# Graph network on one core: a rebuilt opening, eight edge tiles as a batch, three aggregates summed on TensorE

## The chip, the cores and the metric

One core of a Trainium2 chip. The time is that of one execution on the device, in microseconds. The engines (TensorE, VectorE, ScalarE, GpSimd, SyncE) each run their own instruction list in order and wait for each other by semaphores.

## The reference

x is 50000 x 128, float32; src and dst are 12500 edges, sorted by dst.

```
h   = relu(layernorm(x))
h   = h + segment_sum(h[src], dst)
h   = elu(relu(h @ w1 + b1) @ w2 + b2)          # 128 -> 512 -> 512
h2  = h + segment_sum(h[src], dst)
out = x + relu(h2 @ w3 + b3) @ w4 + b4          # 512 -> 512 -> 128
```

## The kernel before

Nodes go in 98 tiles of 512, edges in 98 tiles of 128. A value that enters a matmul is split into a high part (a rounded copy, ScalarE) and a low part (the difference), and each product is three matmuls (`PARTS`), 512 columns each. Products with the 0/1 matrices of the edges take two.

**Main loop.** Step i computes, chunk by chunk (c = 0 to 3, 128 of the 512 features), layer 1 of node tile i + 1, layer 2 of tile i, layer 3 of tile i - 1 (its product with w3, stored as a row of `z_table`), and layer 4 of earlier chunks (`step` in each engine's program, `node_loop`). A second phase, the tail, then corrects the rows of nodes that receive edges, from `z_table`. The order on every engine is written out by hand in these `step` functions.

**First aggregation.** For an edge tile GpSimd gathers rows of x by src (L791), VectorE takes their statistics (L1199 to L1205), GpSimd the power -0.5 (L798), VectorE the bias (L1210), ScalarE h and its high part (L967, L971), VectorE the low part (L1216). TensorE multiplies with the matrix of equal keys (L1397, L1398; VectorE compares the keys, L1194, with a row loaded by SyncE, L633), which sums edges of one dst within the tile. ScalarE copies the sum and GpSimd adds it by an indirect DMA to `agg_table` in DRAM (L806), which was zeroed before. Node tile n loads its 512 rows of that table (L683), when the edge tiles up to n + 2 are scattered.

**From aggregate to layer 1.** GpSimd adds h (L873), VectorE transposes 32x32 blocks (L1262), SyncE stores the tile (L693, four transfers) and loads it feature-major (L699), ScalarE and VectorE split it (L1002, L1267), TensorE does layer 1 (L1370). h itself is normalized like an edge row: statistics (L1240 to L1250), power (L867), bias (L1256), ScalarE (L994).

**Opening.** dst and src are loaded (L620, L622), turned by TensorE, made into tables by VectorE (L1097 to L1142), which also check the order of the edges: `general_case` is 0 when the edges come in order and not too far from their nodes, and the general branches are skipped. Then four edge tiles go one after the other (`for o in range(E0)` on each engine), and between them ScalarE and VectorE split the weights (`split_w`, `low_w`). The node loop starts at step -4, without matmuls in its first steps, so that the last of them normalize and aggregate tiles 0 and 1. Edge tiles from 4 on are handled in the steps, tile i + 7 in step i. ScalarE's queue loads the weights and zeroes the first eight and the last blocks of `agg_table`.

## Time and profile before

| | us |
|---|---|
| median of 3 runs | 3148.04 (3147.49 to 3148.80) |
| profiled execution | 3146.8 |
| its span | 3145.1 |
| TensorE busy (matmul) | 3043.8, 97% |
| VectorE busy | 2150.3, 68% |
| ScalarE busy | 2142.8, 68% |
| GpSimd busy | 1471.0, 47% |
| mean granted TensorE clock | 0.994 |

Busy shares are of the whole span. A view of stretches gives one row for each (start:end, length, then busy us and, in brackets, the number of instructions for PE, PEld, DVE, ACT, POOL, then the granted clock as a share of 2.4 GHz, the share of time that the DMA engines are busy, and GB/s). PE is TensorE's matmuls, PEld its weight loads, DVE VectorE, ACT ScalarE, POOL GpSimd, SPq and ACTq the queues of SyncE and ScalarE. A timeline row has start, duration, engine, line, operation, output and input, count, and in square brackets how long the engine stood idle before and for whom; a matmul's end is modelled, so the distance of starts is what it costs. The chain of waits is followed back from the last instruction and names at each moment what held the end.

### The profile page before, as it was taken

To read this page: it belongs to the slowest core of one execution; us is meant where nothing else is said; L and a number is where in the kernel's file an instruction comes from. 1 tells how busy PE (TensorE), PEld (TensorE's weight loads), DVE (VectorE), ACT (ScalarE), POOL (GpSimd) and SP (SyncE) were. 2 spreads that over 40 slices of the span, in tenths; PEclk is the share of its full clock that TensorE was granted. 3 is DMA by queue.
4 is the path that set the end of the run, shared out by engine and by line. 5 is a ranking of instruction groups with operands and counts; after the bars stand their busy time and mean duration, and the time that the engine had idled before them with its cause. 6 is when DMAs were issued, how large, how long until landed. Compare 5 with 4: busy or idle time off the path is not lost.

```text
span 3145.1 us, 54368 instructions
## 1 busy us (share of the span) xinstructions
PE 3043.8 (97%) x14319; PEld 2522.7 (80%) x14319; DVE 2150.3 (68%) x4558; ACT 2142.8 (68%) x3830; POOL 1471.0 (47%) x1294
## 2 busy tenths in 40 slices
PE   1899999999999999999999999999999999998998
PEld 1788888888888888888888888888888888886997
DVE  4566666766666666666666666667666666656887
ACT  2677777777777777777777777777777777763433
POOL 3334444444444444444444444444444444325776
PEclk9999999999999999999999999999999999998999
DMA  4245444544455444554445544455444554438886
GB/s 146 70 119 135 127 127 130 143 137 126 126 134 143 134 126 125 138 143 131 127 126 138 143 128 128 127 140 142 126 129 127 133 131 117 109 86 270 261 259 192
DMA packets 460329, 440.20 MB, mean 140 GB/s; under 512 B 39274, under 2 KB 341376, under 8 KB 460250
## 3 DMA queue, kind: packets, MB, share of 16 engines
q1 hardware_dynamic: 416580, 356.84, 40.7%
q0 software_dynamic: 39200, 76.39, 9.8%
q10 hardware_dynamic: 4470, 6.10, 0.6%
q8 instruction: 28, 0.46, 0.1%
q14 instruction: 51, 0.42, 0.0%
HBM read 215.00 MB, written 224.89 MB: 140 GB/s over the span
## 4 chain that ended last, share of the span: by engine, by line
PE 90%; POOL 3%; issue 3%; DMA 2%; DVE 1%; ACTq 0%; ACT 0%; SPq 0%; DVEq 0%; POOLq 0%
PE bank L1431 34%; PE bank L1419 34%; PE bank L1370 10%; PE bank L1440 8%; PE bank L1448 1%; POOL out L461 1%; DMA out<-x_res,out_all 1%; PE bank L607 1%; POOL z_out L446 1%; PE bank L597 1%; PE bank L1398 0%; DMA agg_table<-e_sum,rep_all 0%; DMA z_table<-z_out 0%; DMA z_out<-z_table,from_all 0%; DMA nat_i<-in_src 0%
## 5 line engine op out<-in xcount | busy, mean ns | idle before, releaser
L878 POOL TENSOR_TENSOR h_lo<-h,h_hi 128x512 fp32r<-128x512 f32 x392 | 507.8, 1295 | 1442.1 <-ACT h_hi L1025 1442.1
L1419 PE MATMUL bank<-a_hi,w_lo 128*128 128x512 f32 x1568 | 617.4, 394 | 0.0
L1431 PE MATMUL bank<-h_hi,w_lo 128*128 128x512 f32 x1568 | 616.8, 393 | 0.0
L1419 PE MATMUL bank<-a_hi,w_hi 128*128 128x512 f32 x1568 | 613.1, 391 | 0.9 <-DVE h L1287 0.9
L1419 PE MATMUL bank<-a_lo,w_hi 128*128 128x512 f32 x1568 | 613.6, 391 | 0.0
L1431 PE MATMUL bank<-h_lo,w_hi 128*128 128x512 f32 x1568 | 612.8, 391 | 0.0
L1431 PE MATMUL bank<-h_hi,w_hi 128*128 128x512 f32 x1568 | 611.2, 390 | 0.0
L1020 ACT ACTIVATE ex<-ex 128x512 f32<-128x512 f32 x392 | 247.8, 632 | 323.7 <-DVE ex L1280 323.7
L1025 ACT ACTIVATE h_hi<-h 128x512 fp32r<-128x512 f32 x392 | 248.1, 633 | 299.2 <-DVE h L1287 299.2
L1287 DVE SCALAR_TENSOR_TENSOR h<-ex,bank 128x512 f32<-128x512 f32 x392 | 269.3, 687 | 207.1 <-ACT ex L1020 206.2
L1280 DVE TENSOR_SCALAR ex<-bank 128x512 f32<-128x512 f32 x392 | 270.6, 690 | 180.1 <-ACT bank L1015 180.1
L1298 DVE TENSOR_TENSOR a_lo<-bank,a_hi 128x512 fp32r<-128x512 f32 x392 | 268.4, 685 | 136.3 <-ACT a_hi L1034 136.3
L1419 PEld LDWEIGHTS bank<-a_lo,w_hi 128*128 128x128 f32 x1568 | 295.0, 188 | 68.2
L1431 PEld LDWEIGHTS bank<-h_lo,w_hi 128*128 128x128 f32 x1568 | 294.3, 188 | 67.9
L1419 PEld LDWEIGHTS bank<-a_hi,w_hi 128*128 128x128 f32 x1568 | 295.1, 188 | 65.2 <-DVE h L1287 1.4
L1431 PEld LDWEIGHTS bank<-h_hi,w_hi 128*128 128x128 f32 x1568 | 294.5, 188 | 63.7
L1419 PEld LDWEIGHTS bank<-a_hi,w_lo 128*128 128x128 f32 x1568 | 295.0, 188 | 62.7
L1431 PEld LDWEIGHTS bank<-h_hi,w_lo 128*128 128x128 f32 x1568 | 294.6, 188 | 61.7
L1273 DVE TENSOR_TENSOR a_lo<-bank,a_hi 128x512 fp32r<-128x512 f32 x392 | 269.2, 687 | 70.2 <-ACT a_hi L1011 66.4
L1015 ACT ACTIVATE bank<-bank,b_cols 128x512 f32<-128x512 f32 x392 | 259.5, 662 | 71.8 <-PE bank L1419 62.5
L1293 DVE STREAM_TRANSPOSE z_out<-bank 128x512 f32<-128x512 f32 x392 | 280.4, 715 | 10.6 <-PE bank L1431 6.1
L1029 ACT ACTIVATE bank<-bank,b_cols 128x512 f32<-128x512 f32 x392 | 257.8, 658 | 16.8 <-DVE z_out L1293 3.6
(167 smaller groups left out, 5666.0 us busy)
## 6 DMA issues: line engine op xcount, KB each, us to landing
z_table<-z_out SPq DMA_DIRECT2D x390, 256.0 KB, 4.2
own_table<-own SPq DMA_DIRECT2D x96, 320.0 KB, 2.2
x_in<-in_x SPq DMA_DIRECT2D x98, 256.0 KB, 4.5
agg_in<-agg_table SPq DMA_DIRECT2D x98, 256.0 KB, 3.7
hT_table<-h SPq DMA_DIRECT2D x392, 64.0 KB, 2.3
hT<-hT_table SPq DMA_DIRECT2D x98, 256.0 KB, 2.6
x_res<-in_x SPq DMA_DIRECT2D x98, 256.0 KB, 4.0
out<-x_res SPq DMA_DIRECT2D x98, 256.0 KB, 2.1
```

The lines of the kernel that those rows point to most:

```text
L878: pool.tensor_tensor(h2_lo[:, q, c, :], h2[:, c % 2, :], h2_hi[:, q, c, :].bitcast(F32), ALU.subtract)\
L1015: act.activation(Y[c % 2][:, :], Y[c % 2][:, :], ACT.Identity, bias=b2_col[:, c:c + 1])\
L1029: act.activation(ZB(n, k)[:, :], ZB(n, k)[:, :], ACT.Relu, bias=b3_col[:, k:k + 1]).then_inc(r3_ready, 1)
L1273: dve.tensor_tensor(a1_lo[:, q, c, :], L1B(n, c)[:, :], a1_hi[:, q, c, :].bitcast(F32), ALU.subtract)\
L1280: dve.tensor_scalar(ex2[:, c % 2, :], Y[c % 2][:, :], 0.0, None, ALU.min).then_inc(min2_ready, 1)
L1287: dve.scalar_tensor_tensor(h2[:, c % 2, :], ex2[:, c % 2, :], -1.0, Y[c % 2][:, :], ALU.add, ALU.max)\
L1293: dve.transpose(z_out[:, q, :].rearrange("p (g k a) -> p g k a", k=KC, a=Q)[:, :, k, :], ZB(n, k)[:, :].rearrange("p (g a) -> p g a", a=Q) ...
L1298: dve.tensor_tensor(a3_lo[:, k % 2, :], ZB(n, k)[:, :], a3_hi[:, k % 2, :].bitcast(F32), ALU.subtract)\
L1370: last = pe.matmul(ps, left(a, k), right(b, k), start=(k == 0 and m == 0), stop=(k == ks - 1 and m == 2))
L1419: last = pe.matmul(Y[c % 2][:, :], W[2][a][:, k * H + c * P:k * H + (c + 1) * P], A1[b][:, q, k, :], start=(k == 0 and m == 0), stop=(k == ...
L1431: last = pe.matmul(ZB(n, c)[:, :], W[3][a][:, k * H + c * P:k * H + (c + 1) * P], H2[b][:, q, k, :], start=(k == 0 and m == 0), stop=(k == ...
L1440: last = pe.matmul(OB[:, :], W[4][a][:, k * D:(k + 1) * D], A3[b][:, k % 2, :], start=(k == 0 and m == 0), stop=(k == KC - 1 and m == 2))
```

## The change

- Four edge tiles one by one become eight as a batch of two groups of four (`E0 = 8`): GpSimd issues eight gathers, each group's statistics, power, bias, h, high and low part are one pass each. One VectorE pass compares all eight tiles' keys (`batch_index`), a second one the keys of neighbouring tiles, so that TensorE sums a dst over a tile and its successor, and the first edge of each dst gets the whole sum. GpSimd writes these rows without addition (`batch_scatter`), in no order among themselves.
- The aggregates of node tiles 0, 1 and 2 (`DIRECT = 3`) don't pass through DRAM: TensorE turns h into a bank (`turn_h0`) and adds the edge rows of the first 3, 4 and 5 edge tiles by 0/1 matrices of nodes against keys (`node_index`, `direct_sum`); VectorE copies the bank to the feature-major tile (`direct`). Block transpose, store and reload are left out for them.
- The node loop starts at step 0; what the steps before it did is written out ahead. Edge tiles from 8 on are handled in the steps, tile i + 8 in step i.
- dst is loaded by SyncE, src by ScalarE's queue; the first two tiles of x before the key rows are stored; w1 and w2 on ScalarE's queue, w3, w4, the constants and the zeroing (12 blocks in two parts, the last blocks at the end) on SyncE's. The low parts of w2 and w3 are made by GpSimd, those of w1 and w4 by VectorE; each weight has a semaphore of its own.
- Order check and output rows are the same computations (`order_check`, `order_result`, `out_rows`), in between the new parts.

```diff
-    E0, LAG = 4, 2
-    FIRST, LOOP0 = -4, 6
+    E0, LAG = 8, 2
+    DIRECT = 3
+    FIRST, LOOP0 = 0, 6
     LEAD = 4
-    ZERO_FIRST = 2 * LEAD
+    ZERO_FIRST, ZERO_HALF = 12, 6
...
+        b_x, b_h, b_row, b_sum = flat(ex2[:, :, :]), flat(h2[:, :, :]), flat(agg_in[:, :, :]), flat(own[:, :, :])
+        b_hi, b_lo = flat(h2_hi[:, 1, :, :]), flat(h2_lo[:, 1, :, :])
+        b_eq = [flat(a3_hi[:, :, :]), flat(a3_lo[:, :, :])]
+        nodes_i, nodes_f = hT[:, :].bitcast(I32), oT[:, :]
+        n_eq = [[h2_hi[:, 0, t, :] for t in range(3)], [h2_lo[:, 0, t, :] for t in range(4)],
+                [a1_hi[:, 1, 2, :], a1_hi[:, 1, 3, :], a1_lo[:, 1, 2, :], a1_lo[:, 1, 3, :], h2_hi[:, 0, 3, :]]]
...
+            load_ends(sp, 0, dst)
             for n in range(2):
                 sp.dma_start(x_in[:, n, :], node_rows(x, n)).then_inc(x_loaded[n], 16)
+            sp.wait_ge(setup, 4)
+            sp.dma_start(key_rows.rearrange("(t c) -> t c", c=P), nat[0:TE4, 0, :]).then_inc(rows_stored, 16)
             sp.wait_ge(rows_stored, 16)
+            sp.dma_start(b_row, key_rows[None, 0:E0 * P].broadcast_to([P, E0 * P])).then_inc(b_rows, 16)
+            def zero_rows(first, end, k):
+                sp.dma_start(agg_table[first * ROWS:end * ROWS, :].rearrange("(p r j) f -> p r (j f)", p=P, j=SUB),
+                             zeros[:, None, :].broadcast_to([P, end - first, ROWS])).then_inc(agg_zeroed[k], 16)
+            sp.wait_ge(pool_const, 3)
+            load_w(sp, 3, w3)
+            zero_rows(0, ZERO_HALF, 0)
...
+            sp.wait_ge(h0_ready, 1)
+            sp.dma_start(x_in[:, 0, :], node_rows(x, 2)).then_inc(x_loaded[0], 16)
+            zero_rows(ZERO_HALF, ZERO_FIRST, 1)
+            load_w(sp, 4, w4)
+            sp.dma_start(b34_row[:, 0:H], b3[None, :].broadcast_to([P, H])).then_inc(consts_loaded, 16)
+            sp.dma_start(b34_row[:, H:W], b4[None, :].broadcast_to([P, D])).then_inc(consts_loaded, 16)
+            zero_rows(ZERO_LATE, SUM_ROWS // ROWS, 2)
+            general_case = is_general(sp)
...
+                if isinstance(n, int) and n == DIRECT:
+                    sp.wait_ge(scattered[1 - odd], 8 * E0)
...
+            def batch_scatter(o):
+                pool.wait_ge(b_act, COPIED if o < 3 else 3 + COPIED)
+                if o == 3:
+                    pool.wait_ge(agg_zeroed[1], 16)
+                pool.indirect_dma_start(agg_table, bass.IndirectOffsetOnAxis(ap=out_all[:, o:o + 1], axis=0),
+                                        b_sum[:, o * D:(o + 1) * D], None, bounds_check=N - 1, oob_is_err=False)\
+                    .then_inc(scattered[o % 2], 16)
...
+            pool.wait_ge(tables, SRC)
+            for o in range(4):
+                batch_gather(o)
+            node_root(0, 0)
+            batch_gather(4)
+            batch_gather(5)
+            node_root(1, 1)
+            batch_gather(6)
+            batch_gather(7)
+            batch_root(0)
+            low_w(2)
+            batch_root(1)
+            gather(E0, E0 % 2)
             general_case = is_general(pool)
...
+                if edges and i == 0:
+                    for e in (3, 4, 5):
+                        batch_scatter(e)
...
+                if edges and i == 0:
+                    batch_scatter(6)
+                    batch_scatter(7)
...
+                pool.wait_ge(tables, OUT_ROWS)
+                for o in range(3):
+                    batch_scatter(o)
+                node_root(2, 0)
+                low_w(3)
+                pool.sem_inc(h1_ready, DIRECT)
...
+            load_ends(act, 1, src)
+            load_w(act, 1, w1)
...
+            def batch_h(g):
+                act.wait_ge(b_dve, 5 * g + BIAS)
+                for o in range(4 * g, 4 * g + 4):
+                    last = act.activation(b_h[:, o * D:(o + 1) * D], b_x[:, o * D:(o + 1) * D], ACT.Relu,
+                                          bias=b_nmr[:, o:o + 1], scale=b_rstd[:, o:o + 1])
+                last.then_inc(b_act, 1)
+                act.wait_ge(b_act, 3 * g + H_READY)
+                part = slice(4 * g * D, (4 * g + 4) * D)
+                act.activation(b_hi[:, part], b_h[:, part], ACT.Copy).then_inc(b_act, 1)
+            def batch_copy(g):
+                act.wait_ge(b_summed, g + 1)
+                if g == 0:
+                    act.activation(b_sum[:, 0:3 * D], HB[:, 0:3 * D], ACT.Copy).then_inc(b_act, 1)
+                else:
+                    act.activation(b_sum[:, 3 * D:7 * D], OB[:, :], ACT.Copy)
+                    act.activation(b_sum[:, 7 * D:8 * D], HB[:, 3 * D:4 * D], ACT.Copy).then_inc(b_act, 1)
...
+            split_w(1)
+            norm(0, 0, 0)
+            norm(0, 0, 1)
+            split_w(2)
+            norm(1, 1, 0)
+            norm(1, 1, 1)
+            batch_h(0)
+            split_w(3)
+            general_case = is_general(act)
+            act.wait_ge(tables, BIASES)
...
+            with act.If(general_case < 1):
+                upper_hT(0, 0)
+                batch_copy(0)
+                for c in range(KC):
+                    relu_1(0, c)
+                    upper_1(0, c, 0)
+                upper_hT(1, 1)
...
+                    if isinstance(i, int) and i == 0 and c < 2:
+                        with act.If(general_case < 1):
+                            if c == 0:
+                                batch_h(1)
+                                norm(2, 0, 0)
+                                norm(2, 0, 1)
+                            elif c == 1:
+                                batch_copy(1)
+                    if isinstance(i, int) and i == 0 and c == 2:
+                        split_w(4)
...
+            def batch_stats(g):
+                part = range(4 * g, 4 * g + 4)
+                dve.wait_ge(b_got[g], 64)
+                for o in part:
+                    last = dve.bn_stats(b_bn[:, o, :], b_x[:, o * D:(o + 1) * D])
+                last.then_inc(b_dve, 1)
+                dve.wait_ge(b_dve, 5 * g + STAT)
+                for o in part:
+                    last = dve.bn_aggr(b_mv[:, o, :], b_bn[:, o, :])
+                last.then_inc(b_dve, 1)
+                dve.wait_ge(b_dve, 5 * g + AGGR)
+                dve.tensor_scalar(b_mv[:, 4 * g:4 * g + 4, 1], b_mv[:, 4 * g:4 * g + 4, 1], EPS, None, ALU.add)\
+                   .then_inc(b_dve, 1)
+            def batch_bias(g):
+                part = slice(4 * g, 4 * g + 4)
+                dve.wait_ge(b_root, g + 1)
+                dve.scalar_tensor_tensor(b_nmr[:, part], b_mv[:, part, 0], -1.0, b_rstd[:, part], ALU.mult, ALU.mult)\
+                   .then_inc(b_dve, 1)
+            def batch_low(g):
+                part = slice(4 * g * D, (4 * g + 4) * D)
+                dve.wait_ge(b_act, 3 * g + HIGH)
+                dve.tensor_tensor(b_lo[:, part], b_h[:, part], b_hi[:, part].bitcast(F32), ALU.subtract)\
+                   .then_inc(b_dve, 1)
+            def batch_index():
+                dve.wait_ge(b_rows, 16)
+                for d, count in ((0, E0), (1, E0 - 1)):
+                    last = dve.tensor_tensor(b_eq[d][:, 0:count * P].rearrange("p (o c) -> p o c", c=P),
+                                             b_row[:, 0:count * P].rearrange("p (o c) -> p o c", c=P),
+                                             key_all[:, d:d + count, None].broadcast_to([P, count, P]), ALU.is_equal)
+                last.then_inc(b_compared, 1)
+            def node_index(n):
+                for o in range(len(n_eq[n])):
+                    last = dve.tensor_scalar(n_eq[n][o], nodes_f, b_key[:, n, o:o + 1], None, ALU.is_equal)
+                last.then_inc(n_compared, 1)
+            def direct(n):
+                dve.wait_ge(direct_ps, n + 1)
+                wait(dve, hT_lo_ready, n)
+                dve.tensor_copy(permuted(hT[:, :]), by_row(A_BANK[n][:, :])).then_inc(hT_loaded[n % 2], 16)
+                dve.sem_inc(h_flipped, 1)
...
+            norm(0, 0)
+            dve.wait_ge(n_compared, 1)
+            node_index(0)
+            norm_bias(0, 0)
+            norm(1, 1)
+            order_check()
+            norm_bias(1, 1)
+            dve.wait_ge(turned, BIAS_TR)
+            dve.tensor_copy(b_cols[:, :], Y[1][:, 0:NB]).then_inc(tables, 1)
+            low_w(1)
+            batch_stats(0)
+            order_result()
+            batch_bias(0)
+            out_rows()
+            batch_index()
+            batch_low(0)
+            general_case = is_general(dve)
...
+            with dve.If(general_case < 1):
+                batch_stats(1)
+                node_index(1)
+                direct(0)
+                low_hT(0, 0)
+                batch_bias(1)
+                low_1(0, 0, 0)
+                low_1(0, 1, 0)
+                low_1(0, 2, 0)
+                low_1(0, 3, 0)
+                direct(1)
+                low_hT(1, 1)
+                norm(2, 0)
+                node_index(2)
+                edge_index(E0, E0 % 2)
...
+                    if isinstance(i, int) and i == 0:
+                        with dve.If(general_case < 1):
+                            if c == 0:
+                                norm_bias(2, 0)
+                            elif c == 1:
+                                batch_low(1)
+                            elif c == 3:
+                                direct(2)
+                        if c == 3:
+                            low_w(4)
...
+            def batch_sums(first, end, bank, at, ahead):
+                for o in range(first, end):
+                    terms = [(d, part) for d in ((0, 1) if ahead and o + 1 < E0 else (0,)) for part in (b_hi, b_lo)]
+                    for m, (d, part) in enumerate(terms):
+                        last = pe.matmul(bank[:, (at + o - first) * P:(at + o - first + 1) * P], b_eq[d][:, o * P:(o + 1) * P],
+                                         part[:, (o + d) * D:(o + d + 1) * D], start=(m == 0), stop=(m == len(terms) - 1))
+                return last
+            def batch_first(ahead):
+                pe.wait_ge(b_dve, LOW)
+                pe.wait_ge(b_compared, 1)
+                pe.wait_ge(tables, OUT_ROWS)
+                batch_sums(0, 3, HB, 0, ahead).then_inc(b_summed, 1)
+            def batch_rest(ahead):
+                pe.wait_ge(b_dve, 5 + LOW)
+                if ahead:
+                    pe.wait_ge(hT_loaded[1], 16)
+                batch_sums(3, 7, OB, 0, ahead)
+                batch_sums(7, 8, HB, 3, ahead).then_inc(b_summed, 1)
+            def turn_h0(n, q):
+                pe.wait_ge(h0_ready, n + 1)
+                for j in range(SUB):
+                    last = pe.matmul(A_BANK[n][:, j * P:(j + 1) * P], h0[:, q, j * D:(j + 1) * D], ident[:, :],
+                                     start=(j == 0), stop=False)
+                last.then_inc(hT_stored[q], 64)
+            def direct_sum(n):
+                pe.wait_ge(b_dve, LOW if n < 2 else 5 + LOW)
+                pe.wait_ge(n_compared, n + 2)
+                count = len(n_eq[n])
+                for o in range(count):
+                    for m, part in enumerate((b_hi, b_lo)):
+                        last = pe.matmul(A_BANK[n][:, :], part[:, o * D:(o + 1) * D], n_eq[n][o],
+                                         start=False, stop=(o == count - 1 and m == 1))
+                last.then_inc(direct_ps, 1)
...
+            with pe.If(general_case < 1):
+                turn_h0(0, 0)
+                pe.wait_ge(tables, OUT_ROWS)
+                turn_h0(1, 1)
+                direct_sum(0)
+                batch_first(True)
+                for c in range(KC):
+                    layer1(0, c, 0)
+                direct_sum(1)
+            def second_part():
+                pe.wait_ge(a1_lo_ready, KC)
+                turn_h0(2, 0)
+                direct_sum(2)
+                batch_rest(True)
 ...
                 for c in range(KC):
-                    if exists(i + 1):
+                    if isinstance(i, int) and i == 0:
+                        layer2(i, c, q)
                         layer1(i + 1, c, 1 - q)
-                    if exists(i):
-                        layer2(i, c, q)
+                        if c == 1:
+                            with pe.If(general_case < 1):
+                                second_part()
```

## Rows read from the trace of the kernel before

**Rows 1.** Stretches of the span, columns as explained above.
```profile
0.00:66.50 66.50, 7.13 (x25) 5.42 (x25) 25.35 (x100) 15.20 (x33) 25.40 (x41) 1.00 0.50 150
66.50:103.00 36.50, 22.55 (x76) 16.70 (x76) 17.77 (x50) 21.39 (x43) 14.90 (x13) 0.86 0.31 82
103.00:133.20 30.20, 29.24 (x120) 23.63 (x121) 20.61 (x48) 19.20 (x36) 10.72 (x10) 0.94 0.21 53
133.20:2841.40 2708.20, 2708.20 (x12120) 2227.77 (x12119) 1838.99 (x3763) 1971.97 (x3519) 1203.16 (x1028) 1.00 0.49 130
```

**Rows 2.** Chain of waits, two steps: start, us, what ended it.
```profile
133.22 0.74 PE bank L1370 x3
...
136.72 2.75 PE bank L1431 x12
...
161.38 0.74 PE bank L1370 x3
```

**Rows 3.** Timeline, TensorE, layer 1 of tile 0 and of tile 2.
```profile
66.52 0.79 PE L1370 MATMUL bank<-hT_hi,w_hi 128*128 128x512 f32 x1 [3.79 <-DVE hT_lo L1267]
...
71.37 0.63 PE L1370 MATMUL bank<-hT_hi,w_lo 128*128 128x512 f32 x1
...
103.02 0.80 PE L1370 MATMUL bank<-hT_hi,w_hi 128*128 128x512 f32 x1 [2.27 <-DVE hT_lo L1267]
```

**Rows 4.** Chain of waits (first row) and timeline, the tables.
```profile
2.58 5.82 DMA nat_i<-in_src
...
10.52 0.29 DVE L1111 TENSOR_TENSOR nat<-nat 98x127 f32<-98x127 f32 x1
...
10.62 1.21 POOL L791 DMA_INDIRECT e_x<-in_x,src_all  x1 [6.42 <-DVE src_all L1107]
...
12.13 0.97 POOL L791 DMA_INDIRECT e_x<-in_x,src_all  x1 [0.30 <-issue]
...
13.81 0.29 DVE L1128 TENSOR_TENSOR nat<-nat 100x128 f32<-100x128 f32 x1
...
14.80 0.15 DVE L1136 TENSOR_TENSOR nat<-nat,bank 100x1 f32<-100x1 f32 x1
...
16.24 0.26 DVE L1142 CAST out_all<-bank 128x100 int32<-128x100 f32 x1 [0.52 <-PE bank L1391]
```

**Rows 5.** Timeline, statistics and norm of node tile 0.
```profile
48.33 0.86 DVE L1240 BATCH_NORM_STATS2 bn<-x_in 128x6 f32<-128x128 f32 x4
...
49.77 0.17 DVE L1250 TENSOR_SCALAR mv<-mv 128x4 f32<-128x4 f32 x1
...
51.50 1.05 POOL L867 TENSOR_TENSOR rstd<-mv,half_neg 128x4 f32<-128x4 f32 x1 [5.06 <-issue]
...
54.03 1.63 ACT L994 ACTIVATE h<-x_in,nmr,rstd 128x128 f32<-128x128 f32 x4
```

**Rows 6.** VectorE groups by shape: busy us, mean ns, idle before.
```profile
L1194 DVE TENSOR_SCALAR e_eq<-e_row,key_all 128x128 fp32r<-128x128 f32 x98 | 27.7, 283 | 5.0 <-DMA e_row<-key_rows 5.0
...
L1169 DVE TENSOR_TENSOR w_lo<-z_out,w_hi 128x2048 fp32r<-128x2048 f32 x1 | 2.3, 2292 | 2.6 <-ACT w_hi L941 2.6
```

**Rows 7.** Tile e_x up to 120 us, its gathers' landing.
```profile
DMA to landing us min/median/max: 2.6/3.0/7.7
```

**Rows 8.** Timeline, and the instructions of line L1250: VectorE beside GpSimd.
```profile
106.33 1.37 POOL L878 TENSOR_TENSOR h_lo<-h,h_hi 128x512 fp32r<-128x512 f32 x1 [3.31 <-ACT h_hi L1025]
...
106.59 1.24 DVE L1151 TENSOR_TENSOR win_all<-win_all,key_all 128x100 f32<-128x100 f32 x1
...
L1250 DVE TENSOR_SCALAR mv<-mv x98: 169/1272/1291, 49.8 to 2722.9; 128x4 f32<-128x4 f32 x98
```

**Rows 9.** Timeline, around layer 1 of tile 0.
```profile
65.11 0.63 ACT L1002 ACTIVATE hT_hi<-hT 128x512 fp32r<-128x512 f32 x1 [3.46 <-DMA hT<-hT_table]
...
68.20 0.66 ACT L1006 ACTIVATE bank<-bank,b_cols 128x512 f32<-128x512 f32 x1 [0.76 <-PE bank L1370]
...
69.48 0.66 ACT L1006 ACTIVATE bank<-bank,b_cols 128x512 f32<-128x512 f32 x1
```

594 lines of the change are left out of this document (335 added, 259 removed).

## The prediction

> **What bounds the kernel now.** I read the execution in stretches first. From 133.2 to 2841.4 us TensorE is busy 2708.20 of 2708.20 us at its upper clock level, and one node tile takes 161.38 - 133.22 = 28.16 us [rows 1, 2]. There nothing can be won, and the edit leaves the matmuls of that stretch alone. Before 133.2 it is otherwise: layer 1 of tile 0 starts at 66.52, and of the 66.5 us before it TensorE works 7.1; from there to 103.02, where layer 1 of tile 2 starts (step 1), it works 22.6 of 36.5 [rows 1, 3]. So the change is worth what it takes from the start of step 1 (103.02). Every later step follows at 28.16 us on a full engine, and the tail (unchanged but for names of semaphores) starts earlier by as much.
>
> **The change, part by part.** I walk the new order of VectorE, which carries nearly every link, and let the others in where it waits. All times are us from the start of the span.
>
> *Edge lists.* Four small transfers went out on SyncE's queue; the last took 5.82 us and landed at 8.40 [rows 4]. Now two queues issue two each. The last issue then starts near 1.8 instead of 2.58, and with the same 5.82 us it lands at 7.6. Bounds: 6.0 and 8.4. The added iota on GpSimd and its cast end before 6.5, hidden under this wait.
>
> *To the key table:* 10.5 - 8.4 = 2.1 [rows 4], so 9.7. Three new key copies 0.5, statistics of node tile 0 1.6 (48.33 to 49.94 [rows 5]), three compares over 512 columns. One over 128 takes 0.28, and the 2048-column subtract 2.29 [rows 6], so about 0.69 for 512: 2.1. VectorE is at 13.9.
>
> *GpSimd first.* The next VectorE instruction needs the power of tile 0, queued behind four gathers. The first gather starts at 9.8 and the period is 1.5, then 1.3 (0.97 and a gap of 0.30 [rows 4]); they end at 14.9, the power takes 1.05 [rows 5]: 16.1. This is a new wait of 2.2.
>
> *To the first batch.* Bias 0.2, statistics of tile 1 1.6, order check 3.6 (10.52 to 14.10 [rows 4]), tile bias, bias columns and w1's low part 1.1, batch statistics 1.6: 24.2. Its gathers were issued by 15, and even the slowest landing of one, 7.7 [rows 7], is in time. Power 1.05 and batch bias: 25.5. The out rows with their transpose 1.7 (14.80 to 16.50 [rows 4]): 27.2. Then two compares over 1024 and 896 columns (1.2 + 1.1) and the low part of four edge tiles (0.7): 30.2. ScalarE's 1.6 + 0.7 for that batch hide under it.
>
> *A wait that the listing does not show.* On GpSimd the low part of w2 now runs just here, four pieces back to back. Where VectorE met a GpSimd tensor operation, its 128x100 subtract took 1.24, where a compare over 128 columns takes 0.28 [rows 6], ending with GpSimd's operation, and the four-element add to the variances, 0.169 at best, has a median of 1.272 [rows 8]. With pieces of 1.37, VectorE's three operations alternate with them: I add 3.4 and come to 33.6. Bounds 0 and 5.5 (all four pieces).
> The Trainium skill (SBUF — State Buffer, "Who interferes with whom") states that a VectorE operation with two SBUF inputs and a GpSimd one that reads SBUF exclude each other for a whole instruction. The trace agrees in the subtract of 1.24. By that rule this point is 33.6; if it did not hold here, 30.2, and the total would be 3130.
>
> *Branch.* Here VectorE jumps over the general case. GpSimd's longest gap of that sort is 5.06, labelled "issue" [rows 5], VectorE's own in the trace is none that I can see. I take 0; ends 0 and 5.1.
>
> *Layer 1 of tile 0.* TensorE sums from 33.7 in six matmuls of 0.44, the slow spacing ((71.37 - 66.52)/11 [rows 3]): 36.4. VectorE comes later: second batch statistics 1.6, four compares 2.7, the copy from PSUM 0.7: 38.6. To layer 1 it is 66.52 - 65.11 = 1.4 [rows 3, 9]: 40.1. The store to DRAM, reload and first 4 edge tiles are gone from the path. That is 26.4 earlier than 66.52.
>
> *Step 0 gives back nearly half.* ScalarE's relu and copy take 1.28 a chunk (68.20 to 69.48), the first 1.7 after the start [rows 3, 9]: four chunks end at 46.9, VectorE's low part at 47.6, tile 1's copy at 48.3, layer 1 of tile 1 at 49.8. TensorE has work till about 54, then waits for tile 2. VectorE: 49.7, statistics of tile 2 (1.6), five compares (3.4), one edge compare (0.3), statistics of tile 3 (1.6, plus 1.1 against w3's low part on GpSimd), low part, bias, minimum (1.6): 59.3. Exponential, maximum, copy: 61.4. Then ScalarE does the second batch (2.3), the norm of tile 2 (1.65 [rows 5]) and chunk 1's relu and copy (1.3): 66.7. VectorE's two low parts: 68.1. Queued behind TensorE's wait are the sums of tile 2 (10 x 0.44), the other five edge tiles (18 matmuls over 128 columns, some 2), and half of layer 2: 74.5, and 81.4 with the next 30 matmuls at 2.75/12 [rows 2]. ScalarE's chunk 2 meanwhile runs from 77.9 to 84.3, in which eight operations and the split of w4 stand in a row; chunk 3's relu, copy and low part end at 86.3, the copy of tile 2 at 87.0, and layer 1 of tile 2 starts at 88.5.
>
> *Scatters and zeroing.* Eight scatters without addition, some 1.3 each on GpSimd, end near 89 in that order; even at 7.7 to landing, tile 3's aggregate loads about 97 and reaches the feature-major tile near 108, while layer 1 of tile 3 is due at 88.5 + 30.2 = 118.7. Hidden, with 10 spare. Late zeroing, w3, w4 and the constants on SyncE run under VectorE's chain; w3 is wanted only by its split at 28, which may slip to 36. Cover gone, each us there costs one.
>
> **Sum.** Step 1 at 88.5 instead of 103.02: 14.5. Step 1 itself (30.2 [rows 1]) begins after a gap of similar length and I leave it alone. The profiled execution took 3146.8 us (span 3145.1 plus 1.7), so 3132.3; the median of the runs is 1.2 higher: 3133.5, rounded to 3133. Own bounds: edge lists -1.6/+0.8, port -3.4/+2.1, branch +5.1, TensorE's clock -3.4/+2.1 (0.21 between the two spacings; the 16 matmuls over 512 columns that I took as slow, or ten more of them), links that I ordered too strictly -5 (my estimate, a third of step 0's gap): 3120 to 3144.
>
> **Rivals.**
> 1. *The 26.4 us of the earlier layer 1 survive.* If the queues of step 0 do not line up as written above (second batch and tile 2's norm finish under TensorE's work), only the start counts: 3148.0 - 26.4 = 3121.6. With a full TensorE it would be 3109: 90 matmuls at 0.23, the 18 small ones and the turns are 24 us, so step 1 at 64. For: VectorE is busy only 17.8 of 36.5 us there [rows 1]. Against: the chain of single operations through step 0, worked out above.
> 2. *The head start is eaten by late data or the jump.* Gathers, w2 and the broadcast of eight key rows share the transfers with 1.5 MB of zeros; w2 or the batch 5 us late, and the jump 5.1: 10 us, so 3143, no change within what counts. For: slowest gather 7.7 against a median of 3.0 [rows 7]. Against: zeros now go behind them.
> 3. *Slower: the steady step grows.* The edge tile handled in a step is one later and has the other buffer; the transpose of outputs waits for its sum. If TensorE stood still for one spacing more per step, 98 x 0.33 = 32 us: 3133.5 + 32 = 3166. It decides from 0.15 us a step (14.5/98). For: the engine is full, so any wait shows whole. Against: the scatter that an aggregate load waits for is one step earlier than now.
> That the direct way isn't taken at all can be left aside: the same order check chooses the same branch.
>
> **Numbers.** Forecast 0.52, rival 1 0.20, rival 2 0.20, rival 3 0.08. A measurement tells 0.2% (6.3 us) from none, so faster means under 3141.7. Faster: 0.52 + 0.20 + 0.08 of rival 2 = 0.80; same 0.12 (rest of rival 2); slower 0.08. The range 3116 to 3144 leaves out rival 3 and about half of rival 1's lower part.
>
> **What would show it.** Right: layer 1 of tile 0 within 37 to 44, a TensorE gap of 10 us or more near 54 to 68, layer 1 of tile 2 near 88, and 28.16 us a step after that. VectorE's long compares stretched by GpSimd would show the port. Wrong: no such gap, the time of step 1 under 80 (rival 1) or over 97 (rival 2), or a step longer than 28.3 us (rival 3).

## The result, and the profile after

| | before | after |
|---|---|---|
| median of the runs, us | 3148.21 (3147.49 to 3148.80, 4 runs) | 3128.86 (3128.19 to 3131.07, 4 runs) |
| profiled execution, us | 3146.8 | 3128.19 |
| its span, us | 3145.1 | 3126.3 |

The ratio is 0.9940, with a 95% interval of 0.9923 to 0.9957: 19.4 us faster, where 15 were forecast. A second set of runs of the same changed kernel, on another chip beside the experiments, gave 3130.34 against 3146.99, ratio 0.9946 (0.9932 to 0.9960), 16.7 us. The two intervals overlap, so the runs don't tell these two gains apart.

The stretches of the changed kernel, cut at layer 1 of tile 0, of tile 2 (step 1), and at the start of step 2, answer to [rows 1]:

```profile
0.00:40.70 40.70, 9.04 (x47) 8.07 (x47) 24.50 (x91) 12.57 (x23) 22.32 (x38) 1.00 0.68 231
40.70:86.50 45.80, 27.61 (x119) 21.96 (x119) 22.07 (x52) 22.68 (x44) 20.10 (x19) 0.83 0.05 16
86.50:116.70 30.20, 29.57 (x120) 23.82 (x121) 20.55 (x48) 19.24 (x36) 11.53 (x10) 0.93 0.27 73
116.70:2824.70 2708.00, 2708.00 (x12118) 2227.68 (x12118) 1830.99 (x3757) 1968.76 (x3516) 1226.54 (x1025) 1.00 0.48 130
2824.70:3126.30 301.60, 274.41 (x1982) 249.35 (x1980) 248.88 (x599) 114.49 (x203) 214.86 (x204) 0.96 0.81 248
```

The third and fourth rows are those of before, moved: step 1 takes 30.20 again, and the long middle is TensorE at its upper level without a break, 2708.00 us against 2708.20. Everything that changed lies ahead of step 1. The first stretch shrank by 25.8 us, the second grew from 36.50 to 45.80. Layer 1 of tile 2 starts at 86.49 instead of 103.02: 16.5 us. Of the other 2.3 us of the 18.8 between the two spans, 2.1 are in the last stretch (301.6 here; before, the same cut gives 303.7). The tail isn't constant: in the eleven profiled executions of the changed kernel and its variants below it took 300.8 to 304.5 us from the same point (the end of the unbroken stretch).

TensorE's timeline, with its idle time and what ended it, answers to [rows 3]:

```profile
40.73 0.49 PE L1656 MATMUL bank<-hT_hi,w_hi 128*128 128x512 f32 x1 [1.11 <-DVE hT_lo L1474]
...
49.34 0.50 PE L1656 MATMUL bank<-hT_hi,w_hi 128*128 128x512 f32 x1 [0.96 <-DVE hT_lo L1474]
...
64.63 2.04 PE L1718 MATMUL bank<-ident,h 128*128 128x128 f32 x8 [10.89 <-ACT h L1138]
67.03 0.79 PE L1729 MATMUL bank<-a_hi,h_hi 128*128 128x512 f32 x1 [0.35 <-DVE h_lo L1419]
...
86.49 0.80 PE L1656 MATMUL bank<-hT_hi,w_hi 128*128 128x512 f32 x1 [4.42 <-DVE hT_lo L1474]
```

The shape is the forecast one: tile 0 early (forecast 40.1), tile 1 at 49.34 (49.8), then TensorE stands for 10.89 us until ScalarE has the norm of tile 2, sums tile 2's aggregate from 67.03 (68.1), and reaches layer 1 of tile 2 at 86.49 (88.5).

The chain of waits through the opening answers to the first row of [rows 4]; the engine on it is VectorE for most of the way:

```profile
1.91 8.32 DMA nat_i<-in_src
...
17.53 1.08 POOL rstd L907
...
27.09 1.24 DVE b_nmr L1412
28.43 1.13 DVE nat L1331
29.58 1.21 DVE nat L1332
30.81 1.20 DVE nat L1333
...
60.66 1.64 ACT h L1117 x4
62.85 1.63 ACT h L1138 x4
66.29 0.69 DVE h_lo L1419
67.03 4.18 PE bank L1729 x10
71.20 1.96 PE bank L1695 x18
```

Two things stand out. The last of the four edge-list transfers took 8.32 us from issue to landing, against 5.82 [rows 4]. And three operations on one column of at most 100 elements (L1331 to L1333) take 1.13 to 1.21 each. The timeline puts GpSimd's beside them:

```profile
27.05 4.93 POOL L939 TENSOR_TENSOR w_lo<-z_out,w_hi 128x512 fp32r<-128x512 f32 x4
27.09 1.24 DVE L1412 SCALAR_TENSOR_TENSOR b_nmr<-b_mv,b_rstd 128x4 f32<-128x4 f32 x1 [0.74 <-POOL b_rstd L931]
28.25 0.14 DVE L1330 TENSOR_TENSOR nat<-nat,bank 100x1 f32<-100x1 f32 x1
...
29.58 1.20 DVE L1332 TENSOR_TENSOR nat<-nat 100x1 f32<-100x1 f32 x1
...
32.90 1.22 DVE L1426 TENSOR_TENSOR a_hi<-agg_in,key_all 128x1024 fp32r<-128x1024 f32 x1
```

Four VectorE operations (L1412 and L1331 to L1333) each end with one of the four pieces of w2's low part. L1330 stands between the first two; it has one input in SBUF and one in PSUM (the bank), and it takes 0.14 although GpSimd is at work. When the long compares start, at 32.90, GpSimd is through (27.05 + 4.93 = 31.98), and they take 1.22 and 1.08, near the 1.2 and 1.1 forecast for them without a wait. So the wait of VectorE for GpSimd that the prediction put here was there, but it fell on the bias and the output rows, not on the compares.

### The profile page after: what moved, and what is told of

Read it like the earlier page. It is cut to its first block, busy times and chain, and to the rows that moved or that the text cites. A ratio compares the mean times of both kernels' runs of the same rounds, so it can differ in the third digit from the quotient of the medians.

```text
span 3126.3 us, 53920 instructions
## 1 busy us (share of the span) xinstructions
PE 3048.6 (98%) x14381; PEld 2530.9 (81%) x14381; DVE 2147.0 (69%) x4545; ACT 2137.7 (68%) x3820; POOL 1495.3 (48%) x1294
## 4 chain that ended last, share of the span: by engine, by line
PE 90%; POOL 3%; issue 2%; DMA 2%; DVE 2%; ACT 1%; DVEq 0%; ACTq 0%; POOLq 0%
PE bank L1764 34%; PE bank L1750 34%; PE bank L1656 10%; PE bank L1775 9%; POOL out L517 2%; PE bank L1783 1%; POOL z_out L502 1%; DMA z_out<-z_table,from_all 1%; PE bank L666 1%; DMA out<-x_res,out_all 1%; PE bank L656 0%; PE bank L1688 0%; DMA nat_i<-in_src 0%; DMA z_table<-z_out 0%; PE bank L1687 0%
## 5 line engine op out<-in xcount | busy, mean ns | idle before, releaser
L1750 PEld LDWEIGHTS bank<-a_lo,w_hi 128*128 128x128 f32 x1568 | 294.9, 188 | 68.1
L1173 ACT ACTIVATE bank<-bank,b_cols 128x512 f32<-128x512 f32 x392 | 257.8, 658 | 14.5 <-DVE z_out L1500 3.6
```

Source lines behind the costliest of these rows:

```text
L1173: act.activation(ZB(n, k)[:, :], ZB(n, k)[:, :], ACT.Relu, bias=b3_col[:, k:k + 1]).then_inc(r3_ready, 1)
L1750: last = pe.matmul(Y[c % 2][:, :], W[2][a][:, k * H + c * P:k * H + (c + 1) * P], A1[b][:, q, k, :], start=(k == 0 and m == 0), stop=(k == ...
```

## The experiments

All are edits of the changed kernel, but the eighth, which edits the kernel before. Intervals are 95%.

**1. The changed kernel again.** No edit.

> The changed kernel as it is, a second time. In its first trace layer 1 of tile 2 starts at 86.5 us instead of 103.0, the steps after it take as long as before (2708.0 against 2708.2 us), and what follows the last product takes 301.6 instead of 303.7. Theory 1 (the opening alone): the start of that layer falls at 86.5 again, and the last stretch differs from run to run by 1 to 3 us, so that it is at 301 to 304. Theory 2 (the change also shortened the last stretch): it is at 301 to 302 again, in each trace of a changed kernel.

Measured 3130.34 (3129.36 to 3131.13), ratio 0.9946 (0.9932 to 0.9960). Layer 1 of tile 0 at 41.10, of tile 2 at 87.23, the last stretch 303.0: what theory 1 says of the tail, though the start itself came 0.7 later than in the first profile. So one profile against another can't show a shift under about 0.7 us by itself. This run is the base for the next three, which were measured beside it. Experiments 5 to 7 and 9, and then 8, 10 and 11, are two other sets without a run of the changed kernel in them; their ratios are to the kernel before, measured beside them.

**2. Bulk loads after the edge lists.**

```diff
-            for n in range(2):
-                sp.dma_start(x_in[:, n, :], node_rows(x, n)).then_inc(x_loaded[n], 16)
+            sp.dma_start(x_in[:, 0, :], node_rows(x, 0)).then_inc(x_loaded[0], 16)
+            sp.wait_ge(edges_loaded, 64)
+            sp.dma_start(x_in[:, 1, :], node_rows(x, 1)).then_inc(x_loaded[1], 16)
...
-            load_w(act, 1, w1)
...
+            act.wait_ge(edges_loaded, 64)
+            load_w(act, 1, w1)
             load_w(act, 2, w2)
```

> The edge lists landed at 10.2 us although their last issue was earlier than before (8.4). Here tile 1 of x, w1 and w2 are issued only once the lists have landed; tile 0 of x stays ahead. Theory 1 (the bulk loads right behind them slow the small transfers): they land at 7.6 to 8.6, layer 1 of tile 0 starts about 2 us earlier (38.7), and the time falls by 2. Theory 2 (their latency is the same on two queues whatever follows): they land at 10.2 and nothing moves, or w1 and w2 come late and it moves up.

Measured 3129.51 (3127.03 to 3131.01), ratio 0.9943 (0.9929 to 0.9957). Stretches, columns as in [rows 1]: first the changed kernel from 4 to 8 us, then this one. The last figures are the share of the DMA engines and GB/s.

```profile
4.00:6.00 2.00, 0.00 (x0) 0.00 (x0) 0.81 (x3) 1.12 (x1) 0.73 (x4) 1.00 1.07 341
6.00:8.00 2.00, 0.00 (x0) 0.00 (x0) 0.00 (x0) 0.37 (x2) 0.00 (x0) 1.00 0.89 268
```
```profile
4.00:6.00 2.00, 0.00 (x0) 0.00 (x0) 0.81 (x3) 0.00 (x0) 0.73 (x4) 1.00 0.27 90
6.00:8.00 2.00, 0.00 (x0) 0.00 (x0) 0.00 (x0) 0.00 (x0) 0.00 (x0) 1.00 0.07 22
```

With the DMA engines nearly idle, the first VectorE operation on the lists starts at 8.99 instead of 10.25 and 10.16 (the two profiled executions without the edit), and layer 1 of tile 0 at 39.82 instead of 41.10. The direction is that of the theory, the size half of it, and the median moves by 0.8, inside the intervals: the time alone shows no gain. One tile of x is still in flight beside the lists here; whether the rest up to the 7.6 of the prediction is that tile, stays open.

**3. w2's low part after that of tile 0's aggregate.** GpSimd does the same four pieces, later, before its scatters.

```diff
             batch_root(0)
-            low_w(2)
             batch_root(1)
...
                 pool.wait_ge(tables, OUT_ROWS)
+                pool.wait_ge(hT_lo_ready, 1)
+                low_w(2)
                 for o in range(3):
                     batch_scatter(o)
```

> GpSimd makes the low part of w2 only after VectorE has split tile 0 (about 37 us), not beside the out rows. Theory 1 (VectorE's two-input operations and GpSimd's exclude each other): the batch bias and the three small operations of the out rows fall from 1.2 to 0.16 us, 4.2 us in all, layer 1 of tile 0 starts at 36.6 instead of 40.7 and layer 1 of tile 2 at 82.3; time 4.2 lower. Theory 2 (they are slow there for another reason): they stay at 1.2 and nothing moves. Theory 3 (the low part of w2 becomes late for layer 2 of tile 0, due at 41.5): half or less of the 4.2 remains.

Measured 3126.49 (3125.32 to 3128.97), ratio 0.9935 (0.9921 to 0.9948). The timeline:

```profile
27.46 0.16 DVE L1414 SCALAR_TENSOR_TENSOR b_nmr<-b_mv,b_rstd 128x4 f32<-128x4 f32 x1 [0.74 <-POOL b_rstd L931]
...
27.91 0.16 DVE L1334 TENSOR_TENSOR nat<-nat 100x1 f32<-100x1 f32 x1
...
29.16 1.21 DVE L1428 TENSOR_TENSOR a_hi<-agg_in,key_all 128x1024 fp32r<-128x1024 f32 x1
...
30.54 3.78 PE L1720 MATMUL bank<-ident,h 128*128 128x128 f32 x16 [1.60 <-issue]
...
36.26 0.69 DVE L1443 COPY hT<-bank 128x512 f32<-128x512 f32 x1 [1.31 <-PE bank L1731]
...
38.40 0.50 PE L1658 MATMUL bank<-hT_hi,w_hi 128*128 128x512 f32 x1 [0.95 <-DVE hT_lo L1476]
```

The bias went from 1.24 to 0.16, an output-row operation from 1.20 to 0.16. The compare starts 3.74 earlier although the lists landed 0.3 later (VectorE's first use 10.55 against 10.25), so the GpSimd pieces had cost 4.0: theory 1 in its mechanism. Layer 1 of tile 0 gained only 2.3 against the 40.73 of the first profile (2.7 against experiment 1): TensorE, which starts its turns of h after the skipped branch, is now the later one, and VectorE waits 1.31 for the sum. Part of that wait is the sum itself. Its first three matmuls are 0.57, 0.43 and 0.33 apart, where all but the first of the changed kernel's are 0.23 apart, and the six take 2.0 instead of 1.5. Layer 1 of tile 2 starts at 83.10, and all five times lie below the five of experiment 1.

**4. w3's low part after the last scatters of step 0.** Now it ran on GpSimd ahead of step 0.

```diff
                 node_root(2, 0)
-                low_w(3)
                 pool.sem_inc(h1_ready, DIRECT)
...
                     for e in (3, 4, 5):
                         batch_scatter(e)
+                    low_w(3)
```

> GpSimd makes the low part of w3 behind the scatters of edge tiles 3 to 5 in step 0 (about 76 us) and not before step 0. Theory 1: the last node compare, the edge compare and the variance of tile 3 lose 1.1 + 1.0 + 0.8 = 2.9 us, all of it on the path: layer 1 of tile 2 starts at 83.6, time 2.9 lower. Theory 2 (VectorE is not on the path there, ScalarE is): the three operations get short but layer 1 of tile 2 stays near 86.5. Theory 3 (scatters 6 and 7 are delayed by 5 us and with them the aggregate of tile 3): step 1 gets longer than 30.2 us and gives it back.

Measured 3126.39 (3125.34 to 3128.43), ratio 0.9936 (0.9923 to 0.9950). First the changed kernel, then this one:

```profile
52.10 5.31 POOL L939 TENSOR_TENSOR w_lo<-z_out,w_hi 128x512 fp32r<-128x512 f32 x4
...
52.32 1.53 DVE L1434 TENSOR_SCALAR h_hi<-oT,b_key 128x512 fp32r<-128x512 f32 x1
53.77 1.28 DVE L1363 TENSOR_SCALAR e_eq<-e_row,key_all 128x128 fp32r<-128x128 f32 x1
...
56.43 1.01 DVE L1457 TENSOR_SCALAR mv<-mv 128x4 f32<-128x4 f32 x1
```
```profile
52.32 0.48 DVE L1434 TENSOR_SCALAR h_hi<-oT,b_key 128x512 fp32r<-128x512 f32 x1
52.71 0.28 DVE L1363 TENSOR_SCALAR e_eq<-e_row,key_all 128x128 fp32r<-128x128 f32 x1
...
64.13 0.80 PE L1729 MATMUL bank<-a_hi,h_hi 128*128 128x512 f32 x1 [0.36 <-DVE h_lo L1419]
...
75.38 4.98 POOL L939 TENSOR_TENSOR w_lo<-z_out,w_hi 128x512 fp32r<-128x512 f32 x4
...
78.29 3.43 DVE L1385 TENSOR_TENSOR e_h_lo<-e_h,e_h_hi 128x128 fp32r<-128x128 f32 x1
...
84.37 0.80 PE L1656 MATMUL bank<-hT_hi,w_hi 128*128 128x512 f32 x1 [1.90 <-DVE hT_lo L1474]
```

The sum of tile 2 starts 2.9 earlier (64.13 against 67.03): the three stretched operations, 1.05, 1.00 and 0.84 longer, are that. But at its new place the same GpSimd work holds a 128-column subtract of VectorE for 3.43 us (0.28 in the changed kernel), which takes part of it back: layer 1 of tile 2 gained 2.1 against the first profile. All five times lie below the five of experiment 1.

**5. Step 0 in another order.** The second batch's norm on ScalarE moves ahead of step 0, the norm of tile 2 ahead of the exponential, and VectorE does the bias of tile 2 and the batch's low part before the statistics of tile 3.

```diff
                 upper_hT(1, 1)
+                batch_h(1)
...
                     if exists(i):
                         bias_2(i, c)
+                        if isinstance(i, int) and i == 0 and c == 0:
+                            with act.If(general_case < 1):
+                                norm(2, 0, 0)
+                                norm(2, 0, 1)
                         exp_2(i, c)
...
-                            if c == 0:
-                                batch_h(1)
-                                norm(2, 0, 0)
-                                norm(2, 0, 1)
-                            elif c == 1:
+                            if c == 1:
                                 batch_copy(1)
...
                 node_index(2)
+                norm_bias(2, 0)
+                batch_low(1)
                 edge_index(E0, E0 % 2)
...
-                            if c == 0:
-                                norm_bias(2, 0)
-                            elif c == 1:
-                                batch_low(1)
-                            elif c == 3:
+                            if c == 3:
                                 direct(2)
```

> In step 0 TensorE stood still from 53.7 to 64.6 us. ScalarE was idle from 52 to 58.7, waiting for VectorE's first minimum, with the second edge batch and the norm of tile 2 queued behind that. Here ScalarE does the second batch right after the split of tile 1, and tile 2's norm before the first exponential; VectorE does tile 2's bias and the batch's low part right after tile 2's compares. Theory 1 (the gap is only this order): the sums of tile 2 start at 57 to 58 instead of 67.0, layer 1 of tile 2 at 77 instead of 86.5; time 9.5 lower than the changed kernel. Theory 2 (the chain of bias, minimum, exponential, maximum, copy through chunks 0 to 3 is as long by itself): the gap closes but layer 1 of tile 2 gains 3 us or less.

Measured 3122.32 (3119.79 to 3122.93), ratio 0.9920 (0.9906 to 0.9934).

```profile
55.16 1.65 ACT L1138 ACTIVATE h<-x_in,nmr,rstd 128x128 f32<-128x128 f32 x4 [2.52 <-DVE nmr L1464]
...
56.95 1.89 PE L1717 MATMUL bank<-ident,h 128*128 128x128 f32 x8 [3.07 <-ACT h L1138]
...
78.22 0.79 PE L1655 MATMUL bank<-hT_hi,w_hi 128*128 128x512 f32 x1 [4.43 <-DVE hT_lo L1475]
```

TensorE's gap fell from 10.89 to 3.07; the sums of tile 2 start at 58.49 (57 to 58 in theory 1), and layer 1 of tile 2 came 8.3 earlier (9.5), with that of tile 0 where it was (40.88). Most of the gap had been order, not work.

**6. w3's low part in the middle of step 0**, behind the root of the edge tile, instead of ahead of it.

```diff
                 node_root(2, 0)
-                low_w(3)
...
                 if edges and o < TE2:
                     inverse_root(o, q)
+                if edges and i == 0:
+                    low_w(3)
```

> As the run that moved the low part of w3 behind three scatters, but it is now ahead of them, from 68.6 us, where VectorE has nothing to do. There the edge tile's low part took 3.43 us instead of 0.28, because GpSimd held it for three pieces, and 0.8 of the 2.9 us was lost again. Theory 1 (exclusion): the edge low part takes 0.28, layer 1 of tile 2 starts at 83.6; time 2.9 lower than the changed kernel. Theory 2 (later scatters delay the third chunk's low part of layer 2 and so layer 3): step 1 is 1 us or more longer than 30.2.

Measured 3127.03 (3125.28 to 3129.53), ratio 0.9936 (0.9922 to 0.9949). Layer 1 of tile 2 at 83.27, though that of tile 0 is 0.7 later than in the first profile: 3.2 gained, against 2.1 at the place tried before. The edge tile's low part takes 0.28, as theory 1 says, and step 1 isn't longer (30.10 between the timeline's starts, 30.09 in the changed kernel). Another operation of VectorE is held instead, the edge tile's one-column bias at 69.31 (1.24, where it took 0.16), but VectorE then waits 4.24 for ScalarE anyway, so it loses nothing by it. The times don't tell this run from experiment 4, and its interval overlaps that of the changed kernel.

**7. The turns of h ahead of the output rows**, with the edit of the third.

```diff
             general_case = is_general(pe)
+            with pe.If(general_case < 1):
+                turn_h0(0, 0)
+                turn_h0(1, 1)
+            pe.wait_ge(nat_ready, OUT_NAT)
+            pe.transpose(Y[1][:, 0:TE4], nat[0:TE4, 3, :], ident[0:TE4, 0:TE4]).then_inc(turned, 1)
...
             with pe.If(general_case < 1):
-                turn_h0(0, 0)
-                pe.wait_ge(tables, OUT_ROWS)
-                turn_h0(1, 1)
                 direct_sum(0)
```

> The low part of w2 later, as in the run before, and TensorE turns h of tiles 0 and 1 before it waits for the out rows instead of after. In that run VectorE stood 1.31 us until TensorE had summed tile 0. Theory 1 (this turn was the next bound): the gap vanishes, layer 1 of tile 0 starts at 37.1 (38.4), layer 1 of tile 2 at 81.8. Theory 2 (low part of w2 at 42 bounds layer 2 instead): layer 1 of tile 0 gains 1.3, layer 1 of tile 2 half of it or less.

Measured 3130.41 (3128.64 to 3131.55), ratio 0.9947 (0.9933 to 0.9961): a miss.

```profile
25.48 0.15 DVE L1324 CAST general_i<-general 128x1 int32<-128x1 f32 x1
...
27.27 3.77 PE L1717 MATMUL bank<-ident,h 128*128 128x128 f32 x16 [3.55 <-issue]
...
31.25 0.26 DVE L1338 CAST out_all<-bank 128x100 int32<-128x100 f32 x1 [3.71 <-PE bank L1796]
...
34.30 0.80 PE L1728 MATMUL bank<-h_hi 128*128 128x512 f32 x1 [3.09 <-DVE h_lo L1421]
34.89 0.63 PE L1728 MATMUL bank<-h_hi,h_lo 128*128 128x512 f32 x1
...
42.62 0.40 PE L1658 MATMUL bank<-hT_lo,w_hi 128*128 128x512 f32 x1
```

TensorE stands 3.55 us with no releaser in the trace, then does the turns. More than half of this is a wait for `general_i`, the flag that the branch reads, which VectorE has written at 25.63; 1.64 come after that. The transpose that VectorE needs for the output rows is now behind the turns, and VectorE waits 3.71. What was taken off TensorE's end of the chain was put on VectorE's.

Two more things took part, neither of them in a theory. From 34.30 to 42.6, through the sums of tile 0, the first batch and half of layer 1, 512-column matmuls follow each other at 0.43 (L1728 here), in the changed kernel at 0.23. That is the spacing which its sums of tile 2 have at a granted clock of 0.51 (67.0 to 70.6), yet the row of this stretch gives 1.00, so what slowed them stays open. Layer 1 of tile 0 starts at 39.48, straight behind the slow matmuls (38.40 in experiment 3), that of tile 2 at 85.94 (83.10). And every later step is a little longer: from the start of step 2 on, 89 steps take 2506.08 us, in the other traces of the changed kernel and its variants 2504.29 to 2504.34, except experiment 9, which has the same early turns and takes 2506.08 too. These 1.8 us use up what the earlier start of step 1 gives; the traces don't say where in the step the 0.02 us arise.

**8. The loads alone, in the kernel before.** w3, w4, the constants and the late zeroing go to SyncE's queue, behind the first two edge rows.

```diff
-            for n, table in ((1, w1), (2, w2), (3, w3), (4, w4)):
+            for n, table in ((1, w1), (2, w2)):
                 load_w(n, table)
...
             edge_load(1, 1)
+            sp.dma_start(w_raw[3].rearrange("p (k n) -> p k n", k=KC), w3.rearrange("(k p) n -> p k n", p=P))\
+              .then_inc(w_loaded[3], 16)
...
+            sp.dma_start(agg_table[ZERO_LATE * ROWS:SUM_ROWS, :].rearrange("(p r j) f -> p r (j f)", p=P, j=SUB),
+                         zeros[:, None, :].broadcast_to([P, late // ROWS, ROWS])).then_inc(agg_zeroed, 16)
```

> The kernel before with one thing of the change: w3, w4, the constants and the late zeroing are issued by SyncE after the first two edge rows instead of by ScalarE ahead of everything. Theory (the gain is in the batch and the direct sums): ScalarE's first work may start some 5 us earlier, but layer 1 of tile 0 waits for the aggregate's store and reload, 64.5 to 66.5, time at most 2 us under the kernel before. Rival (the load order is a good part of the gain): layer 1 of tile 0 by 60, time 8 or more lower.

Measured 3153.27 (3151.88 to 3155.89) against 3145.89, ratio 1.0019 (1.0010 to 1.0029): slower by 7 by the medians and 6 by the ratio, which neither theory had.

```profile
29.60 0.59 POOL L808 TENSOR_TENSOR e_rstd<-e_mv,half_neg 128x1 f32<-128x1 f32 x1 [16.44 <-DMA agg_table<-zeros]
...
73.32 0.79 PE L1375 MATMUL bank<-hT_hi,w_hi 128*128 128x512 f32 x1 [3.60 <-DVE hT_lo L1272]
```

In the kernel before GpSimd waits for all the zeroing ahead of the power of the first edge tile, since its scatters add. With the zeros behind the weights that wait ended at 29.60; without the edit that instruction ran at 22.86. The 6.7 us reach layer 1 of tile 0 whole (73.32 against 66.52). So in the kernel before this order costs time; the changed kernel can have it because the batch's power waits for no zeroing, and its scatters come later. What the order is worth without that wait isn't tested: VectorE had the statistics that the power needs 2.0 us earlier here (20.60 for 22.62), and ScalarE's first instruction came at 11.31 instead of 22.69.

**9. All five edits together** (2, 3, 5, 6 and 7, so with the early turns).

> All moves together: bulk loads held back, low part of w2 later, h turned early, low part of w3 in GpSimd's gap of step 0, and the new order of step 0. If they add up (1.2 + 4.1 + 1.3 + 2.9 + 9.5, less what two of them take from the same wait): layer 1 of tile 0 at 35.5, layer 1 of tile 2 near 69, time 3113. Rival: GpSimd becomes the bound of step 0 (5.2 us for the low part of w3, 6.5 for five scatters, four low parts of 1.3), layer 3 of tile 0 waits for its last low part, step 1 is 2 to 6 us longer and the time is 3116 to 3119.

Measured 3118.74 (3117.06 to 3119.84), ratio 0.9908 (0.9893 to 0.9923). The edits don't add up: layer 1 of tile 0 comes at 38.83 (35.5), that of tile 2 at 76.20 (69). The time is the rival's, but its mechanism isn't: step 1 takes 28.80, less than the 30.09 of the changed kernel. The slow matmuls of experiment 7 are here again, from 33.65 on, and so are its longer steps.

**10. Without the turns** (edits 2, 3 and 5).

> Changed kernel with three edits: bulk loads after the edge lists, w2's low part behind the low part of tile 0's aggregate, step 0 reordered; the early turns left out. Theory (the turns ahead of the out rows cost 3): layer 1 of tile 0 at 37.5, of tile 2 at 74 to 76, time 3116 to 3118. Rival (step 0 is now bound by its own chain, and a start 2 to 3 us earlier is lost before layer 1 of tile 2): layer 1 of tile 2 at 77 to 78, time 3119 to 3122.

Measured 3116.80 (3115.14 to 3117.69), ratio 0.9897 (0.9881 to 0.9914); layer 1 of tile 0 at 37.35, of tile 2 at 74.73, in or near the theory's ranges. The 3.5 us that layer 1 of tile 0 is ahead of experiment 5 arrive whole at tile 2, so step 0 doesn't swallow them.

**11. And w3's low part in step 0** (edits 2, 3, 5 and 6).

> As the run before it, and w3's low part moved from ahead of step 0 into step 0. Theory: VectorE's node compares there are no longer stretched (2 us), but the minimum or low part of an edge tile meets it later, so layer 1 of tile 2 comes 0 to 1.5 earlier than in the run before, time 3114 to 3118. Rival (it blocks GpSimd's chain for 5 us at the worse place): layer 1 of tile 2 later by 1 to 3, time 3118 to 3121.

Measured 3114.45 (3112.86 to 3117.32), ratio 0.9890 (0.9873 to 0.9906).

```profile
50.84 1.13 PE L1722 MATMUL bank<-ident,h 128*128 128x128 f32 x8 [0.96 <-ACT h L1143]
...
73.46 0.79 PE L1660 MATMUL bank<-hT_hi,w_hi 128*128 128x512 f32 x1 [5.61 <-DVE hT_lo L1480]
```

TensorE's wait for tile 2 is down to 0.96. Layer 1 of tile 2 comes 1.3 earlier than in experiment 10, of which 0.5 is there already in layer 1 of tile 0 (36.86); step 1 takes 29.17, 0.9 less. The last two overlap in their intervals, but both are clear of the changed kernel's. Experiment 9 is this one with the early turns: they start step 1 2.7 us later and stretch the steps after it by 1.8, and its median, from another set, is 4.3 higher. This run has the lowest median here: by the ratios, 0.9890 against 0.9946, it is some 17 us faster than the changed kernel, by reordering alone.

## Why the prediction was right

**The frame held.** Only the start of step 1 counts: 16.5 us of start (forecast 14.5), a middle of 2708.00 us (2708.20), step 1 unchanged at 30.20. The 19.4 us of the medians are 16.5 of opening; the rest is within the tail's own scatter (300.8 to 304.5), and the second set of runs gave 16.7. I count no tail gain.

**Layer 1 of tile 0 came at 40.73 for 40.1 because errors cancelled.** Measured minus forecast, along VectorE's order: the edge lists +2.6 (10.23 for 7.6, outside my bounds of 6.0 to 8.4); from there to the power of tile 0 -0.1; statistics and order check up to the batch's statistics -0.8; the port wait +0.8 (4.2 for 3.4); output rows, compares and low part -0.3; second statistics, four node compares and copy -1.4. They make +0.8; the measured +0.63 differs by rounding.

- *Edge lists: the failed step.* I kept the 5.82 us of the last transfer and moved its start. But both queues now go on to w1, w2 and two tiles of x, and the DMA engines are at 268 to 341 GB/s while the lists are under way, against 17 to 21 before. It took 8.32. Experiment 2 gave back 1.2 to 1.3 of it.
- *Node compares.* Interpolated at 0.69 between two other operations. Three took 1.27 together, 0.42 each, so this was the largest error in the other sense, and in step 0 it hid the wait for GpSimd: five at 3.4 forecast are 2.1 without GpSimd beside them (experiment 4).
- *Port* (the wait of VectorE for GpSimd). Right mechanism, near the right size, wrong victims. I placed it under the compares, as the widest. It falls on what VectorE runs at that moment with two inputs in SBUF: a four-element bias and three one-column operations, each held to the end of a piece. By the rule of the Trainium skill cited in the prediction (SBUF — State Buffer, "Who interferes with whom"), two inputs in SBUF suffice; the trace agrees, at one column too (L1332, 1.20 against 0.16 in experiment 3), and L1330, with one input in PSUM, isn't held (0.14). The same section lets `tensor_scalar`, with one tensor input, meet GpSimd as well when it runs in a two-port mode. L1434 (1.53 against 0.48) is a `tensor_scalar` that was held; the profile doesn't show its mode. In step 0 I had allowed 1.1 for it, and it was 2.9.
- *TensorE.* I took the slow spacing for the sums of tile 0. All but the first went at 0.23, at a granted clock of 1.00 (the upper level) in the first stretch, after sixteen turns right before them. It didn't count, since VectorE was later (38.61). It isn't a rule either: behind the same turns, three of the six distances in experiments 3 and 11 and all six in experiment 10 are 0.32 to 0.57, and in experiment 7, with 3.09 us of idle time ahead, the first is 0.59 and the others 0.43, all in stretches with a granted clock of 1.00.
- *Branch.* VectorE's cost nothing that can be seen, as I took it. TensorE's first matmul comes 0.89 after the one ahead of the branch, which counts only when TensorE is the late one: 1.60 in experiment 3, and 1.64 after the flag was written in experiment 7.

**Step 0.** Forecast and measured: layer 1 of tile 1 49.8 and 49.34, sum of tile 2 68.1 and 67.03, end of the second part's sums 74.5 and 73.0, layer 1 of tile 2 88.5 and 86.49. The gap of 10.89 us was as drawn; experiment 5 shows the cause, the place of two ScalarE passes in the order, by taking 8.3 us out. Of the 2.0 at the end, 1.8 come from ScalarE's chain of chunk 2, which starts 1.2 earlier (76.70 for 77.9) and takes 0.55 less to the end of w4's split (5.85 for 6.4).

**The rivals.** That the 26.4 us survive: 25.8 came, 16.5 stayed; no. But experiments 5 and 11 show that it was within reach of other orders: with the order repaired the start of step 1 is 24.8 and 29.6 us earlier than before. Late data or the jump: the data were late by 2.6, not 10; the jump cost nothing on the path that can be seen. The slower rival: the step stays at 28.16, and the next start after 116.74 is 144.90; no. What stays open: of the change's parts, only the load order was run by itself (experiment 8). How much of the 25.8 us is due to the batch and how much to the direct sums, no run shows.

## What to carry to other kernels

Find the one start from which the main engine is never idle again, and price an edit by what it does to that moment; a 26 us earlier first product was worth 16 because its followers kept an order in which two passes of another engine stood ahead of it. Filler work on GpSimd isn't free when VectorE is the chain: put it where VectorE waits anyway, and look again after each move, since it held another operation at each place tried (in experiment 6 one that had time to spare). Look at what goes out right behind a small load at the head of a kernel: holding the bulk loads back brought the edge lists 1.2 us earlier here, too little to be seen in the median. And a part of a schedule may work only together with the others: the load order of the changed kernel cost the kernel before 6 to 7 us.

## What the runs showed of the hardware that was not expected

- A VectorE operation can be held through several GpSimd operations in a row: 3.43 us for a 128x128 subtract of 0.28 in experiment 4. It began at 78.29, within w3's third piece (1.25 each from 75.38), and ended at 81.72, after the fourth and after the 1.25 us subtract that GpSimd ran next. The four operations of VectorE beside w2's low part got their turn after one piece each.
- A tensor-by-scalar compare of 128x512 float32 took 0.42 us, where the subtract of two 128x512 tensors takes 0.68.
- TensorE's first matmul behind the branch comes 0.9 to 1.6 us late with no releaser in the trace: 0.89 in the changed kernel, 1.60 in experiment 3 with the same code on TensorE, and 1.64 after the flag in experiment 7. What decides between these the runs don't show.
- Matmuls can follow each other at the slow spacing in a stretch whose granted clock is given as 1.00: 0.43 for 512 columns from 34.30 to 42.6 in experiment 7, the spacing that the changed kernel has at 0.51. So the distance of starts is the safer reading.
